# The pseudo-inverse's products of two heads: one block-diagonal 128x128 product against two 64x64 products on opposite quarters of the array

**Profile.** The page is one execution under the profiler, slowest core; times in us unless marked ns, Lnnn a source line. Parts: engine busy times, 40 slices in busy tenths (PEclk is TensorE's granted clock), DMA queues, the critical chain, the costliest instruction groups (busy, mean ns, idle before and its releaser), DMA issues. The chain is left out here.

```text
span 1751.4 us, 28333 instructions
## 1 busy us (share of the span) xinstructions
PE 1589.2 (91%) x8746; PEld 874.3 (50%) x8747; DVE 1044.9 (60%) x2824; ACT 812.3 (46%) x1663; POOL 277.9 (16%) x465
## 2 busy tenths in 40 slices
PE   6997879888999994469999999999779999999999
PEld 3684546666689994223333333333444444444443
DVE  7544476674434448777888888887433444344443
ACT  4433324342435552335667666667523333333333
POOL 0000000334314446211411212121200000000000
PEclk9999899999999997678999999999779999999999
DMA  2999400001611232220210001000241022202200
GB/s 110 171 117 127 50 19 1 26 21 47 242 29 60 61 109 75 68 76 30 82 38 19 25 34 38 25 14 2 97 99 33 22 54 54 48 9 52 54 7 6
DMA packets 122231, 98.53 MB, mean 56 GB/s; under 512 B 39273, under 2 KB 105710, under 8 KB 120950
## 3 DMA queue, kind: packets, MB, share of 16 engines
q1 hardware_dynamic: 114966, 85.19, 24.0%
q0 software_dynamic: 4608, 9.48, 1.5%
q10 hardware_dynamic: 2536, 2.36, 0.4%
HBM read 58.77 MB, written 38.04 MB: 55 GB/s over the span
## 5 line engine op out<-in xcount | busy, mean ns | idle before, releaser
L1230 DVE TENSOR_TENSOR arena_b<-arena_b,arena_a 128x512 f32<-128x512 f32 x256 | 177.1, 693 | 273.4 <-ACT arena_b L1428 263.9
L1121 DVE TENSOR_REDUCE arena_b<-low 128x1 f32<-128x512 f32 x384 | 252.3, 685 | 44.2 <-PE low L1823 40.0
L1398 ACT ACTIVATE arena_c<-high 128x512 f32<-128x512 f32 (+3 forms) x426 | 217.0, 540 | 97.0 <-PE high L1844 95.4
L1823 PE MATMUL low<-arena_a 96*128 96x512 bf16 (+3 forms) x640 | 227.2, 364 | 22.7 <-DMA arena_a<-qk_parts 10.8
L1428 ACT ACTIVATE arena_b<-low,arena_b 128x512 f32<-128x512 f32 x192 | 131.7, 687 | 212.2 <-PE low L1914 212.1
L1914 PE MATMUL low<-xnT,arena_a 128*128 128x512 f32 x384 | 196.8, 595 | 0.8 <-DVE arena_c L1211 0.8
L1823 PEld LDWEIGHTS low<-arena_a 96*128 96x128 bf16 x640 | 64.2, 101 | 217.8 <-DVE arena_b L1121 107.2
L1856 PE MATMUL high<-arena_c,arena_b 128*32 128x512 f32 (+3 forms) x1280 | 157.0, 546 | 0.5 <-ACT arena_c L1398 0.5
L1844 PE MATMUL high<-arena_a 99*128 99x512 bf16 (+3 forms) x426 | 149.0, 355 | 1.9 <-ACT arena_c L1398 1.8
L1398 ACT ACTIVATE arena_c<-low 128x512 f32<-128x512 f32 (+1 forms) x214 | 115.7, 541 | 52.4 <-PE low L1844 51.7
L1924 PE MATMUL low<-arena_b,arena_a 128*128 128x512 f32 x256 | 132.8, 601 | 5.5 <-DVE arena_b L1230 5.5
(11 more groups left out here) (306 smaller groups left out, 2406.1 us busy)
## 6 DMA issues: line engine op xcount, KB each, us to landing
arena_a<-leaf_rows SPq DMA_DIRECT2D x8, 2048.0 KB, 14.1
xbuf<-arena_b SPq DMA_DIRECT2D x2, 7680.0 KB, 54.7
arena_a<-in_w SPq DMA_DIRECT2D x4, 2048.0 KB, 19.4
arena_a<-qk_parts SPq DMA_DIRECT2D x28, 192.0 KB
arena_b<-xbuf SPq DMA_DIRECT2D x80, 64.5 KB, 1.8
ytok<-arena_b SPq DMA_DIRECT2D x2, 2048.0 KB, 32.5
arena_a<-in_f SPq DMA_DIRECT2D x2, 2048.0 KB, 10.0
arena_a<-qk_parts SPq DMA_DIRECT2D x28, 128.0 KB
```

Source lines behind the costliest of these rows:

```text
L1121: nc.vector.tensor_reduce(got, bank[r % SB][:, 0:w], X, ALU.max).then_inc(bank_read, 1)
L1230: nc.vector.tensor_tensor(h, h, pbc[:, c % 2, k // KF, :], ALU.mult).then_inc(weighed, 1)
L1398: nc.scalar.activation(PT[:, n % WR, q0:CH], bank[SB + n % SB][:, q0:CH], ACT.Exp).then_inc(exp_done, 1)
L1823: nc.tensor.matmul(bank[r % SB][:, 0:w], QS[0:M_ROWS, u, qt * P:(qt + 1) * P], KS[0:M_ROWS, u, CH * s:CH * s + w], start=True, stop=True). ...
```

**Starting point.**

| what | value |
|---|---|
| time, median of 3 runs | 1752.05 us (1745.91 to 1752.15) |
| the profiled execution's own time | 1753.22 us |
| its span in the trace | 1751.4 us |
| granted TensorE clock, mean of the span | 0.955 of full speed |
| busy in the span: TensorE matmul, weight load, VectorE, ScalarE | 91%, 50%, 60%, 46% |
| first and last start of the products of the pseudo-inverse (L1564) | 68.3 us and 134.1 us |
| matmul records of L1564 | 464, two for each of 232 float32 products |
| start of the attn3 stage, of G (L1622) | 136.8 us, 230.3 us |

**Computes.**

```python
M, ITERS, H, DH = 64, 6, 8, 64
def _pinv(x, iters=ITERS):
    ax = jnp.abs(x)
    norm = jnp.max(ax.sum(-1)) * jnp.max(ax.sum(-2))
    z = jnp.swapaxes(x, -1, -2) / norm
    I = jnp.eye(x.shape[-1], dtype=x.dtype)
    for _ in range(iters):
        xz = x @ z
        z = 0.25 * z @ (13 * I - xz @ (15 * I - xz @ (7 * I - xz)))
    return z
...
attn1 = softmax(q @ k_l.T); attn2 = softmax(q_l @ k_l.T); attn3 = softmax(q_l @ k.T)
out = attn1 @ _pinv(attn2) @ (attn3 @ v)
```

**Change tried.** The zero quarters are no longer stored or multiplied. A tile of two heads becomes 128x64: head 0 on partitions 0 to 63, head 1 on partitions 64 to 127. Each product of two heads becomes two 64x64 products: head 0 uses the array's rows 0 to 63 and writes PSUM partitions 0 to 63, head 1 uses rows 64 to 127 and writes partitions 64 to 127. The evacuations by VectorE and ScalarE take 128x256 instead of 128x512. The transposes of A become products with a 64x64 identity. W is kept in the same form and evacuated by one instruction per tile instead of two; G stays block-diagonal, since attn1's product needs it so, is cleared beforehand and is written by four 64x256 copies instead of two of 128x512. The product for G is split in the same way.

```diff
-        QL, KL, M3, M1, A, AT, Z0, Z1, ZT0, ZT1, XZT, U = (block(i) for i in range(12))
+        QL, KL, M3, M1 = (block(i) for i in range(4))
+        A, AT, Z0, Z1, ZT0, ZT1, XZT, U = (halves(i) for i in range(4, 12))   # [P, BP, 64]
-        W, G = QL, KL
+        W, G, T2 = halves(0), KL, U
...
-            nc.vector.memset(A, 0.0)
...
-            for j in range(2):
-                r = slice(64 * j, 64 * j + 64)
-                last = nc.vector.tensor_tensor(A[r, :, r], T2[r, :, :], r2[r, :].unsqueeze(2).to_broadcast([64, BP, 64]), ALU.mult)
-            last.then_inc(soft2, 1)
+            nc.vector.tensor_tensor(A, T2, r2[:, :].unsqueeze(2).to_broadcast([P, BP, M]), ALU.mult).then_inc(soft2, 1)
...
-                        src = bank[pinv_bank(it, stage) + k][:, :].rearrange("p (g c) -> p g c", g=PR)
+                        src = bank[pinv_bank(it, stage) + k][:, 0:PR * M].rearrange("p (g c) -> p g c", g=PR)
                         nc.vector.scalar_tensor_tensor(U[:, g, :], src, -1.0,
-                                                       idk[:, stage, :].unsqueeze(1).to_broadcast([P, PR, P]),
+                                                       idk[:, stage, :].unsqueeze(1).to_broadcast([P, PR, M]),
                                                        ALU.mult, ALU.add).then_inc(u_ready, 1)
...
-            then(nc.vector.memset(W, 0.0))
+            nc.vector.memset(G, 0.0)
...
-                    for j in range(2):
-                        r = slice(64 * j, 64 * j + 64)
-                        last = nc.vector.tensor_scalar(W[r, k, r], bank[6 + k % 2][r, 0:64], r3[r, k:k + 1], None, ALU.mult)
-                    last.then_inc(w_ready, 1)
+                    nc.vector.tensor_scalar(W[:, k, :], bank[6 + k % 2][:, 0:M], r3[:, k:k + 1], None, ALU.mult).then_inc(w_ready, 1)
...
+            head_rows = [slice(M * j, M * j + M) for j in range(2)]
...
-                    last = nc.tensor.transpose(bank[b][:, g * P:(g + 1) * P], A[:, b * PR + g, :], ident[:, :])
+                    for r in head_rows:
+                        last = nc.tensor.matmul(bank[b][r, g * M:(g + 1) * M], A[r, b * PR + g, :], ident[r, r],
+                                                start=True, stop=True, skip_group_check=True)
...
                     for g in range(k * PR, (k + 1) * PR):
-                        last = nc.tensor.matmul(bank[o + k][:, (g % PR) * P:(g % PR + 1) * P], lhsT[:, g, :], rhs[:, g, :],
-                                                start=True, stop=True)
+                        for r in head_rows:
+                            last = nc.tensor.matmul(bank[o + k][r, (g % PR) * M:(g % PR + 1) * M], lhsT[r, g, :], rhs[r, g, :],
+                                                    start=True, stop=True, skip_group_check=True)
```

More of the change, by code:

```diff
@@ L236, in tower @@
         ident = sb("ident", [P, P])
-        idk = sb("idk", [P, 3, P])
+        idk = sb("idk", [P, 3, M])
         centre = sb("centre", [P, P])
@@ L268, in block, with halves @@
             return arena_b[:, i * BP * P:(i + 1) * BP * P].rearrange("p (g c) -> p g c", g=BP)
-        QL, KL, M3, M1, A, AT, Z0, Z1, ZT0, ZT1, XZT, U = (block(i) for i in range(12))
+        def halves(i):
+            return arena_b[:, i * BP * P:i * BP * P + BP * M].rearrange("p (g c) -> p g c", g=BP)
+        QL, KL, M3, M1 = (block(i) for i in range(4))
+        A, AT, Z0, Z1, ZT0, ZT1, XZT, U = (halves(i) for i in range(4, 12))
         Z, ZT = [Z0, Z1], [ZT0, ZT1]
-        W, G = QL, KL
+        W, G, T2 = halves(0), KL, U
         P3 = arena_c[:, 0:2 * T].rearrange("p (s n) -> p s n", s=2)
@@ L277, in tower @@
         wqkv = arena_b[:, 12 * BP * P:12 * BP * P + 1536]
-        wqT, wkT = Z1[:, 0:PR, :], ZT1[:, 0:PR, :]
+        wqT, wkT = block(7)[:, 0:PR, :], block(9)[:, 0:PR, :]
         wout = arena_b[:, 13824:13824 + 512].rearrange("p (g d) -> p g d", g=PR)
@@ L281, in tower @@
         xl = arena_b[:, 15616:15616 + P]
-        T2 = U.rearrange("p g c -> p (g c)")[:, 0:512].rearrange("p (g m) -> p g m", g=BP)
         mx2 = sb("mx2", [P, BP])
@@ L842, in _ @@
                     dve.wait_ge(pinv_mm, pinv_count(it, 3, k))
-                    src = bank[4 + k][:, :].rearrange("p (g c) -> p g c", g=PR)
+                    src = bank[4 + k][:, 0:PR * M].rearrange("p (g c) -> p g c", g=PR)
                     nc.vector.tensor_scalar(Z[(it + 1) % 2][:, g, :], src, 0.25, None, ALU.mult).then_inc(z_ready, 1)
-            then(nc.vector.memset(W, 0.0))
+            nc.vector.memset(G, 0.0)
             for i in range(BP + 2):
@@ L868, in _ @@
                     dve.wait_ge(w3_ready, k + 1)
-                    for j in range(2):
-                        r = slice(64 * j, 64 * j + 64)
-                        last = nc.vector.tensor_scalar(W[r, k, r], bank[6 + k % 2][r, 0:64], r3[r, k:k + 1], None, ALU.mult)
-                    last.then_inc(w_ready, 1)
+                    nc.vector.tensor_scalar(W[:, k, :], bank[6 + k % 2][:, 0:M], r3[:, k:k + 1], None, ALU.mult).then_inc(w_ready, 1)
             for k in range(2):
                 dve.wait_ge(g_mm, k + 1)
-                nc.vector.tensor_copy(G[:, k * PR:(k + 1) * PR, :],
-                                      bank[6 + k][:, :].rearrange("p (g c) -> p g c", g=PR)).then_inc(g_copied, 1)
+                for j in range(2):
+                    r = slice(64 * j, 64 * j + 64)
+                    last = nc.vector.tensor_copy(G[r, k * PR:(k + 1) * PR, r],
+                                                 bank[6 + k][r, 0:PR * M].rearrange("p (g c) -> p g c", g=PR))
+                last.then_inc(g_copied, 1)
             def soft1(t):
@@ L1269, in _ @@
                 nc.scalar.copy(AT[:, k * PR:(k + 1) * PR, :],
-                               bank[k][:, :].rearrange("p (g c) -> p g c", g=PR)).then_inc(at_copied, 1)
+                               bank[k][:, 0:PR * M].rearrange("p (g c) -> p g c", g=PR)).then_inc(at_copied, 1)
             keep_v(range(V_LM + V_SOFT, V_LM + V_SOFT + V_NORM))
@@ L1276, in _ @@
                     act.wait_ge(u_ready, 6 * it + k + 1)
-                    nc.scalar.copy(XZT[:, g, :], bank[pinv_bank(it, 0) + k].rearrange("p (g c) -> p g c", g=PR)).then_inc(xzt_ready, 1)
+                    nc.scalar.copy(XZT[:, g, :], bank[pinv_bank(it, 0) + k][:, 0:PR * M].rearrange("p (g c) -> p g c", g=PR)).then_inc(xzt_ready, 1)
                 for stage in range(3):
@@ L1282, in _ @@
                     act.wait_ge(pinv_mm, pinv_count(it, 4 if it + 1 < ITERS else 3, k))
-                    nc.scalar.mul(ZT[(it + 1) % 2][:, g, :], bank[pinv_bank(it, 4) + k].rearrange("p (g c) -> p g c", g=PR),
+                    nc.scalar.mul(ZT[(it + 1) % 2][:, g, :], bank[pinv_bank(it, 4) + k][:, 0:PR * M].rearrange("p (g c) -> p g c", g=PR),
                                   0.25).then_inc(zt_ready, 1)
@@ L1621, in _ @@
                 for g in range(PR):
-                    last = nc.tensor.matmul(bank[6 + k][:, g * P:(g + 1) * P], ZT[ITERS % 2][:, k * PR + g, :], W[:, k * PR + g, :],
-                                            start=True, stop=True)
+                    for r in head_rows:
+                        last = nc.tensor.matmul(bank[6 + k][r, g * M:(g + 1) * M], ZT[ITERS % 2][r, k * PR + g, :],
+                                                W[r, k * PR + g, :], start=True, stop=True, skip_group_check=True)
                 last.then_inc(g_mm, 1)
@@ L1952, in host @@
     f["c_ident"] = eye
-    f["c_idk"] = np.ascontiguousarray(np.stack([7 * eye, 15 * eye, 13 * eye], axis=1))
+    both = np.concatenate([eye[0:M, 0:M], eye[0:M, 0:M]])
+    f["c_idk"] = np.ascontiguousarray(np.stack([7 * both, 15 * both, 13 * both], axis=1))
     f["c_centre"] = eye - np.float32(1 / P)
```

**After the run.** New time over old: 1.0033, so close to no change.

The changed kernel takes 1756.11 us (median of 20 runs, 1744.38 to 1769.95), the kernel before 1750.95 us (20 runs, 1745.91 to 1758.3): a ratio of 1.0033, with a 95% interval of 1.0017 to 1.005. It is slower by about 5 us, and its runs scatter over 26 us instead of 12. The profiled execution took 1750.08 us, less than the median; the one read for before took 1753.22 us. So the two traces are compared stage by stage, not by their ends.

A forecast was written before the change was run, and what follows sets the result against it. TensorE was taken as the limit where the change acts. 24 us from the loop's groups, less 1 to 2 us of waits, plus 2 to 3 us from other work, made 25 us: 1727 us, between 1719 and 1745.

The forecast's parts named there:

- a group would take about half as long: In the loop, 32 records of 64 columns overlap on opposite quarters: 0.96 us per group, saving 0.83 us.
- Little is given back: In the loop, waits on the chain through U and XZT, and two last steps lacking a V tile, cost 1 to 2 us.
- the 24 us saved in the loop: Over the loop's 29 groups, 0.83 us saved on each makes 24 us.
- waits for U and XZT: Chain between groups: 1.3 us through U, about 1.85 with XZT, against 1.8 of products and V; each step's first group just waits.
- Columns are paid for, weight loads are hidden: Old loop's groups and V tiles: both cost about 0.85 ns per column, so columns set TensorE's time, not weight loads.
- The 2 to 3 us forecast from shorter work before the loop and from the product for G: Outside the loop: shorter reductions, scalings and copies before it, and the product for G, bring 2 to 3 us.
- The 11.00 us that the prediction calls a step: Old loop: TensorE is busy for all of a step's 11.00 us at full granted clock, VectorE for half.
- The way to the other side that the prediction named: Loop rival: no quarter overlap, some 10 ns extra per record, group 2.05 us, loop +7.5 us, about 1758 us; no own chance given.

**Why the prediction was wrong.**

The kernel was forecast to fall by 25 us, from the 1752 then known to 1727 us; it rose by about 5. The main cause: the new loop uses up TensorE's instructions faster than they are brought in while zero-filling transfers occupy the DMA engines. With these fills (zeros and markers written to buffers of a later stage) held back until the loop is done, the loop of the changed kernel took 47.0 us instead of 67.8, and the kernel 18.8 us less than the old kernel with the same fills held back (1743.3 against 1762.1 us).

- That a group would take about half as long, since opposite quarters of the array run at once, came out: 32 records of 64x64 were forecast at 0.96 us and took 0.98 in a row, against 1.79 us for the old group of 16. The reason fits the time, though no run has products on one quarter alone.
- "Little is given back" is the step that failed: of the 24 us saved in the loop, only 1 to 2 us were to be lost again, in waits for U and XZT, the copies that the next group needs. The sum had no term for instructions. They come in transfers of 16 KB, here called blocks, one for about 127 matmul records. The old loop ran 84 records in 11.0 us, so a block lasted 16.6 us; blocks came 14 to 18 us apart, as they were used up, and TensorE never stopped. The new loop, when nothing holds it up, has 165 records in 8.0 us, so a block lasts 6.2 us; under the fills blocks came 7 to 12 us apart. TensorE stopped six times, 11.9 us in all, with nothing to wait for but "issue". The waits that the sum did price did not show: with the fills held back the timeline of the loop has no idle time.
- The stops cost more than themselves. Without them the loop takes 47.0 us, with them 67.8, so 20.8 us were given back. The 8.9 us beyond the stops are about what half clock behind them costs: V tiles (the 128x512 full-array products between the groups) take 2.0 us instead of 1.05 there, and a mean granted clock of 0.87 over 67.8 us comes to 8.8 us. With the fills held back the granted clock is 1.00 all through the loop, so it is idling, not the smaller products, that lowers it.
- It isn't the quarter products that suffer. The old kernel with added 128x64 products, hence more records in the same time, stopped eight times under the fills (11.2 us, loop 156.2 us) and never without them (139.5 us). The old loop itself takes 65.9 us with the fills and without them.
- "Columns are paid for, weight loads are hidden" was wrong, though it did no harm to the sum. With each full product split into two of 64 columns, a record still took 110 ns and the loop grew from 65.9 to 117.4 us: the old group was limited by its full-array weights, and 128 columns happen to take as long. By this, what the change saves would come from the weight loads of two quarters going on together; that is argued and not shown, since no run takes the two apart.
- Even the free loop is 47.0 us, where the forecast saving of 24 us leaves 41.9 (43 to 44 with the waits that did not come). The sum had no term for the change between quarter and full-array products, which costs 0.1 to 0.2 us: a V tile takes 1.05 us between quarter groups, 0.86 between full ones, and the last records ahead of it 0.1 more; 16 tiles make some 4.6 us of the 5.1.
- The 2 to 3 us forecast from shorter work before the loop and from the product for G came to about 0.7: from the V tiles behind the group at 45 us to the loop 20.5 us instead of 20.9, from the start of G to the attn1 stage 2.5 instead of 2.8.
- The 11.00 us that the prediction calls a step are the width of the stretch it read; a step took 11.5 us. Nothing in its sum rests on it.
- The way to the other side that the prediction named, quarters that don't overlap, did not come about; the one that did was not among the rivals. That the rival's 1758 us lies near the measured 1756 is chance.

The Trainium skill, in "Runtime: NRT & Kernel Launch", section Instruction fetch mechanics, says that engines fetch instructions by DMA in 16 KiB blocks of 256 and calls the cost of a block boundary "mostly hidden". The size agrees with the traces (62 transfers, 1.02 MB); that it is hidden holds for the old loop and not for the new one, which stood still for 11.9 us. In "TensorE: Matmul & The Clock Gate", section LDWEIGHTS (loading the stationary operand), it gives columns / 1.2 ns for a weight load, by which, as an estimate, 128 columns take 107 ns; the 110 ns per record of the split products agree.

What stays open: the loop is only 1.5 to 1.9 us longer than before in the two traces of the changed kernel, and the medians differ by 4 to 5. The rest was not found. In both these traces the loop also starts later (69.4 and 71.0 us against 68.3), after a group at 45 us that ran at a lower clock (3.4 to 3.6 us instead of 2.05), but the same dip stands in the trace of the changed kernel with fills held back and in two of the old kernel's variants, and is missing in the others. The attn3 stage varied between 84 and 94 us from trace to trace with its clock (84.2 us at 1.00, 93.5 at 0.89). The wider scatter of the changed kernel's times also goes with the clock: of its 20 runs the fastest (1744 us) had a mean of 0.955, the slowest (1770 us) 0.943. What exactly holds an instruction transfer back, the number of waiting packets or their small size, was not tried.

**What to carry to other kernels.**

When a change replaces few long instructions by many short ones, count the instructions per microsecond that the engine will then need, and how long a block of them will last. The spacing of instruction transfers in the trace before does not say how fast they could come: it was 14 to 18 us here because no more was used, and the limit, 7 to 12 us under the fills, only showed once the loop wanted a block every 6.2 us. So look behind the change for idle time that nothing in the trace ends, in the middle of groups and at equal counts of instructions, and try the stage with its bulk transfers held back. Bulk transfers that cost nothing on paper, since nobody waits for them, should not lie under such a stage. To hold them back had its own price here (10 us, most of it a wait for small loads that now landed behind the fills), so the better cure is a place for them, not only a later one.

**What the runs showed of the hardware that was not expected.**

- An engine can be idle for want of instructions: 0.8 to 2.8 us each time in the first trace after, 0.7 to 3.7 us in the second, at the same places of the instruction list, 126 to 128 matmul records (with as many weight loads) apart.
- Under the fills an instruction transfer held a DMA engine for 0.9 to 2.2 us, yet transfers came 7 to 12 us apart; without the fills 5 to 7 us, as fast as they were used up.
- After a stop of 2.09 us TensorE ran at half rate for some 6 us (83.43 to 89.34).
- A matmul record with full 128x128 float32 weights took 110 ns with 64 columns and 112 ns with 128.
